# Four cross-attention layers on eight cores: context and tokens turned on TensorE, a new order of the first transfers, and other places for independent pieces of work

## What was changed

- The transposes of context and tokens are no longer loaded (two transfers of 512 KB each); TensorE turns the loaded context and tokens through PSUM instead (16 more identity transposes), and ScalarE and VectorE split them from there. The 26 identity transposes at the start become 8.
- The first two chain units and the first kv unit come in halves, in another order, and the tokens are loaded early. The first two key pieces of the wide attention are computed between the turns of the context's norm, ahead of the first narrow key.
- In the narrow attention pieces can stand behind a slot's scores or behind its turn as well; the table of pieces and of weight splits is another, and some small steps of the first slots stand in other slots.
- In the wide attention TensorE computes the queries of two heads in each odd iteration, one ahead of the scores and one later, in place of one in each iteration.
- The rows added to x before the last MLP's sum (two operations of GpSimd) wait until the low part of the hidden values of its fourth and fifth step (of eight) is made.

```diff
+NARROW_AT = {"read query": 2, "out half high": 1, "out half low": 2, "bias": 4, "fold": 6, "fold read": 6,
+             "swapped 0": 2, "swapped 1": 3, "mask": 5, "shift": 1}
...
+PIECE_POINTS = {3: (1, 1), 5: (1, 1), 6: (1, 1), 8: (1, 1), 9: (1, 1), 10: (1, 1), 12: (2, 2), 13: (1, 1), 14: (0, 1), 15: (1, 1), 16: (1, 1), 17: (0, 1), 19: (1, 1), 20: (1, 1)}
...
-WARM_UP = 26
+WARM_UP = 8
...
-place_pieces(0, "narrow", [1, 3, 4, 5, 7, 8, 9, 10, 11, 12, 12, 13, 13, 14, 15, 16, 18, 19, 20, 21])
-place_pieces(20, "mlp0", [8])
-place_pieces(21, "channel", [1, 2, 3, 4, 6, 7, 9])
-place_pieces(28, "wide0", ["turn", "turn", "turn", "late", 4, 4, 5, 5, 6, 6, 7, 7, 8, 8, 9, 9, 10, 10, 11, 11, 12, 12, 13, 14, 15, 15, 16, 17, 18])
-place_pieces(57, "wide1", ["turn", "turn", "late", "first", 2, 9, 9])
+place_pieces(2, "narrow", [3, 5, 6, 8, 9, 10, 11, 12, 12, 13, 13, 14, 15, 16, 17, 19, 20])
+place_pieces(19, "mlp0", [0, 8])
+place_pieces(21, "channel", [1, 2, 3, 4, 7, 8])
+place_pieces(27, "wide0", ["turn", "turn", "late", "first", 1, 4, 4, 5, 5, 6, 6, 7, 7, 8, 9, 9, 10, 10, 11, 11, 13, 13, 14, 14, 15, 15, 16, 16, 17, 18])
+place_pieces(57, "wide1", ["turn", "turn", "late", "first", 0, 1, 3])
...
-            load_chain(0)
+            sp.dma_start(kv_raw[:, 0:TOK], a["kv"][0][:, 0:TOK]).then_inc(first_kv_loaded[0], 16)
             sp.dma_start(columns[:, :], a["columns"]).then_inc(columns_loaded, 16)
-            sp.dma_start(given["x0"], a["xT"].rearrange("(k p) n -> p k n", p=P)).then_inc(given_loaded["x0"], 16)
+            load_half(0, FIRST_HALF[0])
+            sp.dma_start(x[:], a["x"].rearrange("(t p) d -> p t d", p=P)).then_inc(x_loaded, 16)
+            load_half(0, 1 - FIRST_HALF[0])
             sp.dma_start(mask_bytes[:, :], a["mask"].broadcast_to([P, TOK])).then_inc(mask_loaded, 16)
-            load_chain(1)
-            sp.dma_start(given["ctx"], a["ctxT"].rearrange("(k p) n -> p k n", p=P)).then_inc(given_loaded["ctx"], 16)
-            load_kv(0)
-            load_chain(2)
+            load_half(1, FIRST_HALF[1])
+            sp.dma_start(kv_raw[:, TOK:], a["kv"][0][:, TOK:]).then_inc(first_kv_loaded[1], 16)
+            load_half(1, 1 - FIRST_HALF[1])
             sp.wait_ge(channel_zeroed, 2)
             for s in range(2):
                 sp.dma_start(key_value_blocks[HALVES[s], :, HALVES[s]], a["channel_nm"]).then_inc(channel_loaded, 16)
             sp.dma_start(fold_in[:], a["channel_lo"]).then_inc(channel_loaded, 16)
+            load_chain(2)
+            for s in range(2):
+                swap_values(0, s)
+            load_kv(1)
             sp.dma_start(rows[:].rearrange("p r d -> p (r d)"), a["rows"]).then_inc(rows_loaded, 16)
-            sp.dma_start(x[:], a["x"].rearrange("(t p) d -> p t d", p=P)).then_inc(x_loaded, 16)
             load_chain(3)
-            swap_values(0, 0)
-            load_kv(1)
-            swap_values(0, 1)
             for place in PLACES[1:]:
...
+            def turn_given(name, s, source):
+                bank = given_banks[name][s]
+                transpose_half(bank, s, source).then_inc(given_full, 1)
...
+                    behind_scores, behind_turn = PIECE_POINTS.get(slot, (0, 0))
+                    if slot not in (L1_START, NARROW_SLOTS - 1):
+                        fill("narrow", slot, pieces=slice(0, behind_scores))
                     if slot == 9:
                         turn_normal("x1", 0, x_norm)
                     for g, start in enumerate(NARROW_START):
                         if 0 <= slot - start - 2 < UNITS:
                             narrow_turn(g, slot - start - 2)
+                        if g == int(slot >= L1_START + 2) and slot not in (L1_START, NARROW_SLOTS - 1):
+                            fill("narrow", slot, pieces=slice(behind_scores, behind_turn))
...
             def wide(i):
                 wide_query(i, 0)
                 fill(f"wide{i}", "first")
+                wide_query(i, 1)
                 for it in range(HEADS + 3):
-                    if it + 1 < HEADS:
+                    if it % 2 and it + 1 < HEADS:
                         wide_query(i, it + 1)
                     fill(f"wide{i}", it, pieces=slice(0, 1))
                     if it < HEADS and it % 2 == 0:
                     late_projections(i, it, "attend")
                     if it == HEADS and i == 1:
                         wide_attend(i, HEADS - 1)
+                    if it % 2 and it + 2 < HEADS:
+                        wide_query(i, it + 2)
...
             for s in range(2):
+                pe.wait_ge(c_loaded[s], 16)
+                turn_given("ctx", s, c)
+            for s in range(2):
                 turn_normal("ctx0", s, c_norm)
+                key_or_value(s)
+            narrow_key(0, 0)
+            pe.wait_ge(x_loaded, 16)
             for s in range(2):
-                narrow_key(0, s)
+                turn_given("x0", s, x)
+            narrow_key(0, 1)
+            for s in range(2):
                 first_queries(s)
...
+            def chain_high_half(b, half):
+                act.wait_ge(chain_half_loaded[b][half], 16)
+                nc.scalar.activation(chain_half(chain_hi, b, half), chain_half(chain_raw, b, half), ACT.Identity).then_inc(
+                    out_half_high if (b, half) == (1, 1 - FIRST_HALF[1]) else chain_high, 1)
...
-                act.wait_ge(given_loaded[name], 16)
-                nc.scalar.activation(to[:, :, part], given[name][:, :, part], ACT.Identity).then_inc(given_high, 1)
+                act.wait_ge(given_full, 2 * GIVEN.index(name) + s + 1)
+                nc.scalar.activation(to[:, :, part], given_banks[name][s][:, :].rearrange("p (k n) -> p k n", k=KT),
+                                     ACT.Identity).then_inc(given_high, 1)
...
-            chain_high_part(0)
-            act.wait_ge(columns_loaded, 16)
-            for s in range(2):
-                turned_high("ctx0", s, c0T_hi)
-                given_high_part("x0", s, xT_hi)
-            chain_high_part(1)
-            narrow_read_query(0, 0)
             for s in range(2):
                 given_high_part("ctx", s, cT_hi)
+            first_kv_high(0)
+            act.wait_ge(columns_loaded, 16)
+            turned_high("ctx0", 0, c0T_hi)
+            chain_high_half(0, FIRST_HALF[0])
+            turned_high("ctx0", 1, c0T_hi)
+            read_key(0, 0)
+            given_high_part("x0", 0, xT_hi)
+            chain_high_half(0, 1 - FIRST_HALF[0])
+            given_high_part("x0", 1, xT_hi)
+            read_key(0, 1)
+            chain_high_half(1, FIRST_HALF[1])
+            narrow_read_query(0, 0)
             narrow_read_key(0, 1, range(KT * QH))
-            kv_high_part(0)
+            first_kv_high(1)
...
             statistics("ctx", 0, c)
-            statistics("ctx", 1, c)
+            row_statistics("ctx", 1, c)
+            scale_rows("ctx", 0, c, c_norm)
+            deviation("ctx", 1)
+            given_low_part("ctx", 0, cT_hi, cT_lo)
+            first_key_low()
+            given_low_part("ctx", 1, cT_hi, cT_lo)
+            scale_rows("ctx", 1, c, c_norm)
+            chain_low_half(0, FIRST_HALF[0])
...
             for s in range(2):
+                pool.wait_ge(hidden_low_, 3 * STEPS + s)
                 add_row("mlp1", s)
...
-    lay["xT"], lay["ctxT"] = lay["x"].transpose(0, 2, 1), lay["ctx"].transpose(0, 2, 1)
```

More of the change, by code:

```diff
@@ L80 @@
 CHAIN += [("mlp1", "w1", i) for i in range(2)] + [("mlp1", "w2", i) for i in range(2)]
[L83 removed]
+FRONT = [["ctx0", "k0", "v0", "k1", "fold", "heads0", "out0", "v1", "x1", "q1", "heads1", "out1", "x2", "key",
           "value", "query"],
@@ L137 @@
 place_splits("kv", 1, "narrow", [3, 7, 9, 13])
[L138 to L150, removed]
+place_splits("kv", 5, "mlp0", [4, 7])
+place_splits("kv", 7, "channel", [3])
+place_splits("kv", 8, "wide0", [2, 4, 6, 9, 12, 13, 15, 16])
+place_splits("chain", 2, "narrow", [2, 7, 12, 18])
+place_splits("chain", 6, "mlp0", [0, 2, 5, 7])
+place_splits("chain", 10, "channel", [8])
+place_splits("chain", 11, "wide0", [5, 5, 7, 7, 11, 11, 15])
+place_splits("chain", 18, "wide1", [0, 2, 2, 7, 10, 10, 15])
+place_splits("chain", 25, "mlp1", ["turn", "turn", 2])
+IN_TURN_BANK = [1]
 LAST_IN_TURN_BANK = [None, None]
@@ L285, in raw_loads @@
         def raw_loads(u):
-            return sum(raw_slot(e) == raw_slot(u) for e in range(u + 1))
+            return sum(raw_slot(e) == raw_slot(u) for e in range(1, u + 1))
         def col(name, i=0):
@@ L328, in cross_attention_stack @@
         kv_loaded = [sem(f"kv_loaded{i}") for i in range(2)]
+        first_kv_loaded = [sem("first_key_loaded"), sem("first_value_loaded")]
+        chain_half_loaded = [[sem(f"chain{b}_loaded{half}") for half in range(2)] for b in range(2)]
         chain_high, chain_low, kv_high, kv_low, kv_shifted, learned_key = (sem(s) for s in (
             "chain_high", "chain_low", "kv_high", "kv_low", "kv_shifted", "learned_key"))
```

(57 more changed lines are left out.)

90 lines of the change are left out of this document (59 added, 31 removed).

## The program it belongs to

```
def layer_norm(x, w, b): return (x - mean) * rsqrt(var + 1e-5) * w + b
# x, ctx: 64 sequences x 64 tokens x 256. All float32.
# layer 0: 16 heads of 16; the keys and values come from layer_norm(ctx)
a = layer_norm(ctx); Q = x @ Wq.T; K = a @ Wk.T; V = a @ Wv.T
x = x + tanh(gate) * (softmax(mask(Q K^T / 4)) V @ Wo.T)
# layer 1: 16 heads of 16, then an MLP of 1024
h = x + attention(layer_norm(x), ctx); x = h + gelu(layer_norm(h) @ fc_w + fc_b) @ proj_w + proj_b
# layer 2: attention between channels, normalised over the last axis
A = softmax(einsum('bct,bcs->bts', Wn inorm(x) + bn, Wm inorm(ctx) + bm)); x = Wo (Wl ctx + bl) A^T + bo + x
# layer 3: twice a wide attention (16 heads of 128, one learned key and value more), then an MLP of 1024
x = x + wide(layer_norm(x), ctx, wq1 ...); x = x + wide(layer_norm(x), ctx, wq2 ...)
out = x + (gelu(layer_norm(x) @ w_fc1 + b_fc1) @ w_fc2 + b_fc2)
```

## The kernel as it stood

| What | Before |
|---|---|
| Median of 3 runs | 410.95 us (410.34 to 445.76) |
| The profiled execution's own time | 412.26 us |
| Its span (slowest core, core 2) | 410.5 us |
| Spans of the 8 cores | 404.5 to 410.5 us |
| TensorE busy / weight loads busy | 94% / 83% of the span |
| VectorE / ScalarE / GpSimd busy | 59% / 59% / 31% |
| Moved by DMA | 32.42 MB, mean 79 GB/s |
| TensorE by 40 equal slices, busy tenths | 6787999899899999999999999999989999999897 |

### Profiler output for the unedited kernel

One profiled execution on the slowest core, in us unless ns is written; L12 is line 12 of the kernel. 1 busy time (PEld: TensorE's weight loads), 2 busy tenths in 40 slices (PEclk: granted clock), 3 DMA queues, 4 the chain that ended last, 5 costly groups with the idle time before them and its releaser, 6 DMA issues.

```text
span 410.5 us, 8394 instructions; the slowest of 8 cores (404.5 to 410.5 us)
## 1 busy us (share of the span) xinstructions
PE 386.1 (94%) x3234; PEld 339.7 (83%) x3234; DVE 242.6 (59%) x495; ACT 242.2 (59%) x456; POOL 127.1 (31%) x150
## 2 busy tenths in 40 slices
PE   6787999899899999999999999999989999999897
PEld 6786788787799876676899899899868889889897
DVE  6646776856684485645455634554646556576742
ACT  3747665557586575446565645646457565676762
POOL 2454644463113052112542634044404111111300
PEclk9869999999999999999999999999999999999999
DMA  7954233220032504100205332051001310311001
GB/s 187 263 160 149 80 108 137 66 77 2 2 122 83 209 0 155 51 2 1 79 2 180 136 121 75 7 178 53 2 0 53 105 51 2 103 54 53 2 2 51
DMA packets 9991, 32.42 MB, mean 79 GB/s; under 512 B 1312, under 2 KB 3168, under 8 KB 9952
## 3 DMA queue, kind: packets, MB, share of 16 engines
q1 hardware_dynamic: 9952, 31.88, 24.2%
HBM read 30.31 MB, written 0.52 MB: 75 GB/s over the span
## 4 chain that ended last, share of the span: by engine, by line
PE 63%; issue 20%; ACT 6%; DVE 4%; POOL 4%; DMA 3%; SPq 1%; POOLq 0%; ACTq 0%; DVEq 0%
PE bank L483 32%; PE bank L891 6%; PE bank L731 5%; PE bank L873 4%; DMA chain_raw<-in_chain 3%; POOL probs_wide L1783 2%; PE bank L786 2%; PE bank L634 2%; PE bank L851 2%; PE bank L805 2%; PE bank L467 1%; PE bank L863 1%; PE bank L603 1%; ACT q_block L1050 1%; PE bank L614 1%
## 5 line engine op out<-in xcount | busy, mean ns | idle before, releaser
L1783 POOL TENSOR_TENSOR probs_wide<-exp_wide,inv_sum 128x256 f32<-128x256 f32 x32 | 19.6, 613 | 120.6 <-DVE inv_sum L1599 120.6
L1310 DVE TENSOR_TENSOR chain_lo<-chain_raw,chain_hi 128x1024 fp32r<-128x1024 f32 x28 | 39.2, 1413 | 17.7 <-ACT chain_hi L990 17.7
L1208 ACT ACTIVATE q_wide<-bank,columns 128x512 f32<-128x512 f32 x32 | 22.0, 687 | 38.2 <-PE bank L483 38.0
L1736 POOL TENSOR_TENSOR kv_lo<-kv_raw,kv_hi 128x512 fp32r<-128x512 f32 x22 | 31.1, 1437 | 30.5 <-ACT kv_hi L996 30.5
L483 PE MATMUL bank<-xT_hi,chain_hi 128*128 128x256 f32 (+1 forms) x148 | 38.8, 344 | 1.6 <-ACT q_wide L1208 0.9
L990 ACT ACTIVATE chain_hi<-chain_raw 128x1024 fp32r<-128x1024 f32 x28 | 29.1, 1053 | 15.1 <-DMA chain_raw<-in_chain 8.9
L483 PE MATMUL bank<-xT_lo,chain_hi 128*128 128x256 f32 (+1 forms) x148 | 36.7, 329 | 0.1
L483 PE MATMUL bank<-xT_hi,chain_lo 128*128 128x256 f32 (+1 forms) x148 | 36.3, 327 | 0.0
L1714 POOL TENSOR_TENSOR rstd<-rstd,minus_half 128x2 f32<-128x2 f32 x14 | 10.2, 729 | 71.6 <-DVE rstd L1346 71.6
L891 PE MATMUL bank<-chain_hi,head_hi 128*128 128x256 f32 x104 | 30.3, 291 | 0.0
L483 PE MATMUL bank<-kv_hi,cT_hi 128*128 128x256 f32 x128 | 27.7, 298 | 2.0 <-ACT early_store L1007 2.0
(11 more groups left out here) (194 smaller groups left out, 1070.2 us busy)
## 6 DMA issues: line engine op xcount, KB each, us to landing
chain_raw<-in_chain SPq DMA_DIRECT2D x28, 512.0 KB, 4.3
kv_raw<-in_kv SPq DMA_DIRECT2D x11, 768.0 KB, 4.6
contexts<-in_kv SPq DMA_DIRECT2D x5, 768.0 KB, 4.2
v_there<-v_here SPq DMA_DIRECT2D x8, 128.0 KB, 3.5
rows<-in_rows SPq DMA_DIRECT2D x1, 640.0 KB, 10.1
contexts<-in_ctx SPq DMA_DIRECT2D x2, 256.0 KB, 3.5
x_norm<-in_xT SPq DMA_DIRECT2D x1, 512.0 KB, 7.8
early_store<-in_ctxT SPq DMA_DIRECT2D x1, 512.0 KB, 12.7
```

The costliest lines, as they stand in the source:

```text
L1208: nc.scalar.activation(q_wide[:, h % 2, :], front[0][:, :], ACT.Identity, bias=col(f"bq_w{i}", h)).then_inc(front_read[0], 1)
L1310: nc.vector.tensor_tensor(chain_lo[:, at, :], chain_raw[:, b % CHAIN_RAW, :], chain_hi[:, at, :].bitcast(F32), ALU.subtract).then_inc(chai ...
L1736: nc.gpsimd.tensor_tensor(kv_lo[:, at, part], raw_of(u)[:, part], kv_hi[:, at, part].bitcast(F32), ALU.subtract).then_inc(kv_low, 1)
L1783: nc.gpsimd.tensor_tensor(probs_wide[:, h % 2, :, :], exp_wide[:, h % 2, :, 0:SEQ], inv, ALU.mult).then_inc(w_normed, 1)
```

## Measured

Faster: a run takes 2.8% less time than it did.

The changed kernel took 399.94 us (median of 5 runs, 399.15 to 400.38) beside 411.28 us for the kernel before in the same session: a ratio of 0.972, with a 95% interval of 0.9689 to 0.9752. It is 11.3 us faster, where 6.8 us were forecast. In the later sessions the kernel before took 409.97 to 410.61 us, and the changed kernel was not run again there. Taken off their times (400.96, 399.75 and 403.40 us) this leaves 398.9, 398.9 and 398.8 us. So 398.9 us is an estimate of the changed kernel in the later sessions, and a cost read against 399.94 us comes out about 1 us too small. The run of 445.76 us in the table before is a disturbed one and not part of the ratio.

What follows compares the result with a forecast made beforehand. The prediction took TensorE, busy 94% of the span, to bound the kernel. Its terms, 2.5 + 2.8 - 1 + 1 + 1 + 0.5 = 6.8 us gained, gave 404.2 us, with a range from 398.5 to 409.5 us.

Steps and rivals of the forecast that it cites:

- TensorE bounds the kernel, and the idle and slow time lies mostly in the first 35 us: Whole kernel: TensorE is busy 94% of the span; what can be won lies mostly in the first 35 us.
- Earlier scores, 2 to 3 us: At the start: transposes leave a queue 0.96 busy, half a weight unit serves the first key; scores 2 to 3 us earlier.
- wait of 3.25 us ahead of the first score: TensorE idle before the first scores at 21.58 us, until a key block that ScalarE reaches after the second weight unit.
- Two key pieces in idle time, 2.8 us: At the start: two key pieces, 1.4 us each, move into idle time and are worth 2.8 us later.
- 16 more transposes cost 1 us: At the start: 16 new transposes fill time that was idle and cost perhaps 1 us of it.
- A better kept clock gives back 1 us: At the start: TensorE's clock, 0.66 and 0.60 of full speed in two windows, is better kept, giving back 1 us or so.
- 3.7 us of the prediction: Matmul time lost to the clock from 10 to 15 us and 20 to 25 us: 1.7 + 2.0 us.
- Late row additions, 1 us: At the end: GpSimd's row additions overlap two subtractions that take 2.38 us; moving them saves about 1 us.
- Pairs of queries and the new table, 0.5 us: Pairs of queries and the new table fill gaps where few are left: 0.5 us.

Runs made afterwards that it cites:

- the old start alone: Changed kernel with 26 identity turns, both transposes loaded, old first-weight order, key pieces in slots 1 and 2, old ScalarE and VectorE order: 401.63 us, ratio 0.9785.

## Review

### Why the prediction was right in direction and range, and short in size

The measured time, 399.94 us, is faster as forecast, inside the range of 398.5 to 409.5 us, and 4.3 us below the forecast of 404.2 us. It is 2.8% faster, and "faster by over 2%" had been given a chance of 0.36, less than the 0.61 of "within 2%". That the sum came out in the range is in part luck: it counts 2.5 us for an earlier first score that did not come, and next to nothing for the small steps and the later places, which gave most.

The gain has two main causes of like kind, both orders of work. The first is the order of the first 45 us, that is the start (transposes turned and not loaded, new order of the first weights, two key pieces ahead of the first key) and the small steps of the first slots of the narrow attention (the reading of the second queries, the bias blocks, the channel fold and the places of mask and swapped values). With both put back, and the pieces of slots 1 to 5 with them, the kernel took 405.5 us, 5.5 us more. The second is the places of the key and value pieces and of the weight splits in the channel attention, the wide attentions and the last MLP. With them put back the kernel took 403.4 us, 3.5 us more, and from layer 1's first score to the end of the last product TensorE took 338.7 us in place of 334.1 us, 4.6 us more. These differences are against 399.94 us. The runs with parts put back were made in later sessions, in which the changed kernel would have taken an estimated 398.9 us (from the times of three kernels that keep its start, less the microseconds by which their stretch behind layer 1's first score is longer: 400.96 - 2.0, 399.75 - 0.8 and 403.4 - 4.6). Against it the two causes are worth 6.6 and 4.5 us. In that stretch behind layer 1's first score the pairs of wide queries are worth 2.0 us and the late row additions 0.8 us. With the 4.6 us this makes 7.4 us where the stretch became only 5.7 us shorter, so the parts there overlap and are not to be added up.

- *TensorE bounds the kernel, and the idle and slow time lies mostly in the first 35 us.* Half right. On the profiled cores the part up to layer 1's first score became 6.1 us shorter (4.1 us by the medians of the 8 cores), but the stretch from there to the end of the last product became 5.8 us shorter too (339.8 to 334.0 us).
- *Earlier scores, 2 to 3 us.* This step failed. The first score came at 22.36 us in place of 21.58 us, and by the medians of the cores at 21.2 us in place of 19.6 us. On the profiled cores TensorE started on the queries only at 19.00 us, in place of 13.67 us. Which part of the new start delays them is not shown. Without the two key pieces ahead of them the first score came at 20.3 us, where two kernels of the same session that kept the pieces had 20.3 and 20.7 us. What became shorter is what follows: from the first score to layer 1's first score TensorE took 39.2 us in place of 44.6 us. The prediction also took the wait of 3.25 us ahead of the first score for one on ScalarE. The key block that ended it was VectorE's, which stood behind VectorE's own split of the second weight unit. VectorE's timeline of the kernel before:

```profile
17.23 2.89 DVE L1310 TENSOR_TENSOR chain_lo<-chain_raw,chain_hi 128x1024 fp32r<-128x1024 f32 x1 [0.17 <-ACT chain_hi L990]
20.04 1.40 DVE L1380 TENSOR_SCALAR k_block<-bank,columns 128x512 f32<-128x512 f32 x2
```

- *Two key pieces in idle time, 2.8 us.* The kind of gain was right and the size too large. With the pieces moved back into two narrow slots, the way from the first score to layer 1's first grew by 1.7 us (40.9 us beside 39.2 us) and the kernel took 400.5 us: 0.6 us more than 399.94 us, 1.6 us more than the estimate of 398.9 us. The first slot grew by the full 1.4 us of a piece, the second by 0.5 us alone.
- *16 more transposes cost 1 us.* Wrong in sign. With both transposes loaded from memory instead, the first key piece started at 10.86 us in place of 9.12 us, the first score at 22.6 us (median) where other kernels of that session had 20.3 to 20.7 us, and the kernel took 401.3 us. So the turns were a gain of 1.3 us, or 2.4 us against the estimate.
- *A better kept clock gives back 1 us.* The kind was right, and the place was another. In the kernel before, one core's clock never fell, and it took 43.7 us from the first score to layer 1's first. Three cores with falls before 20 us only took 43.8 to 44.1 us, and four with falls between 20 and 40 us took 45.2 to 46.6 us. The changed kernel takes 39.2 us. So up to 2.8 us go with the clock on the slowest cores, and 4.5 us are gained without it. (The 3.7 us of the prediction count whole windows, of which TensorE was busy 4.03 and 3.42 of 5 us.) The falls before 20 us cost little: with the old start alone the clock fell to 0.50 there on two cores, whose first scores came at 19.6 and 19.9 us beside 18.9 us on the core without a fall, and all three took 42.0 us from there to layer 1's first. With start and small steps both put back, the two cores whose clock did not fall between 30 and 40 us took 44.4 us, and the six whose clock fell there, to 0.53 at the lowest, 45.3 to 46.8 us.
- *No term: the small steps of the first slots.* With start and small steps both put back, ScalarE had weight splits and query copies from 29.51 to 32.41 us in front of the first turned probabilities, TensorE waited 1.86 and 0.67 us for ScalarE, and then started its pairs of 256 columns 0.43 us apart for over 2 us, in place of 0.24 us. The change moves the small steps by one to four slots so that they no longer stand there. They were not priced at all, and this is the largest omission: with them alone put back the kernel took 402.1 us, and 42.5 us from the first score to layer 1's first, 3.2 us more. The Trainium skill, in "TensorE: Matmul & The Clock Gate", Part 1, "What's actually happening", says that a gate sets the array's clock by how busy it has been recently. By that rule a wait in ScalarE's queue costs more than its own length, and the traces here agree: pairs at 0.43 us after the waits, 0.24 us without them.
- *Late row additions, 1 us.* About right. Without the late wait three subtractions with an addition beside them took 3.00 us, where one alone takes 0.69 us, and the stretch behind layer 1's first score was 0.8 us longer on all cores. The time did not show it, 399.75 us, since its first scores happened to come 0.9 us earlier. The Trainium skill, in "SBUF — State Buffer", "SBUF: two separate sides", says that a VectorE operation with two SBUF inputs and a GpSimd operation that reads SBUF exclude each other from a shared pair of ports; the 3.00 us agree.
- *Pairs of queries and the new table, 0.5 us.* This is the term that was mis-sized most. With each put back alone the times rose by 1.0 and 3.5 us against 399.94 us, and TensorE's stretch behind layer 1's first score by 2.0 and 4.6 us. It was set low because TensorE showed hardly any idle time behind 120 us. With the old table the waits on GpSimd's probabilities, on the copied queries and on GpSimd's low parts came to 3.6 us, none over 0.9 us long and some outweighed by a shorter one elsewhere. The pairs' effect showed in no idle row of the kernel before, only in the length of a merged row: 32 score matmuls took 1.58 us, where with the pairs most such rows of wide attention 1 take 1.20 us.

Not told apart: pieces and weight splits in the later table; the small steps and the pieces of slots 1 to 5 in the run with both parts put back; and what the clock itself costs, since the cores whose clock fell may also have waited more. The new places in the narrow slots behind the fifth and in MLP 0 were not undone by themselves.

### What to carry to other kernels

Near a start where the engines hand work to one another, price the small copies in the queue of the engine that feeds the bottleneck, and move those that are not needed yet: here that was worth 3.2 us between the first score and layer 1's first. Read what a part is worth from a stretch of the trace that repeats from core to core, and not only from times of different sessions. By the times two parts cost 1.7 and 2.1 us alone and 5.5 us together; in the stretch they cost 2.8, 3.2 and 6.2 us, so that they simply add up. In a stretch that reads as 97% busy, compare the lengths of like rows (1.58 against 1.20 us) and sum the waits under 1 us; moving equal work between slots was worth 4.6 us there. Work moved into idle time gains less than its length where the slots that it leaves had gaps too: two pieces of 2.8 us gave 1.7 us.

### What the runs showed of the hardware that was not expected

- The granted clock and the pace of the matmuls do not always agree. In the changed kernel the key pieces run with pairs of 512 columns 0.85 us apart, in a window of 10 to 15 us whose granted clock is 1.00; in the kernel before such pairs start 0.47 us apart at 28 us. TensorE's timeline:

```profile
10.14 1.05 PE L517 MATMUL bank<-cT_hi,kv_lo 128*128 128x512 f32 x2
10.99 1.05 PE L517 MATMUL bank<-cT_lo,kv_hi 128*128 128x512 f32 x2
```

  The two paces are as 1.8 to 1, near the two levels of 1.2 and 2.4 GHz; so the pace has to be read from the starts of like rows as well.
- The length of the warm-up moved the clock's falls and not the time. With 8 identity turns in the kernel before in place of 26, the falls of 0.50 to 0.95 between 10 and 30 us went, and six cores had falls of 0.63 to 0.96 between 30 and 40 us where three had them with 26, at 410.5 us beside 410.6 us.
